# Scores of the fourth pair of windows one turn ahead, second normalisation later, in a fused window-attention and expert block

## The edit

The scores and logits of pair 3 are made in the turn before, at its end, as those of pairs 0 to 2 are; the first scores move ahead of the values of pair 2, and the up products are spread anew around the scores (2, 3, 4, 3 of them). The transposes of the second normalisation stand behind the query chunks 1 and 2 on TensorE, and their copy on ScalarE behind the copies of those. The last exponential stands behind the copies of `k2` and `q0`. VectorE makes the statistics of the second normalisation after the probabilities of pair 2; GpSimd takes the second `combine` before the root. The order of the `mm` banks (`FRONT`) follows.

```diff
--- before.py
+++ after.py
@@ -67,7 +67,7 @@
 VALUES = [f"v{n}" for n in range(PAIRS)]
 UPS = [f"up{n}" for n in range(UP)]
 PREP = ["T1", "k0", "k1", "k2", "q0", "v0", "q1", "q2", "v1", "v2", "v3"]
-FRONT = ["y", "T1", "k0", "k1", "k2", "q0", "T2", "v0", "q1", "q2", "gate", "v1", "v2", "v3"]
+FRONT = ["y", "T1", "k0", "k1", "k2", "q0", "v0", "q1", "q2", "T2", "v1", "gate", "v2", "v3"]
 TAIL = UPS
 FRONT_LAST = ["y", "T2", "gate"]
 FIRST_TURN = -2
@@ -531,7 +531,7 @@
             pe.wait_ge(mirror_step, 1)
             nc.tensor.transpose(ps_h[:, 0:N], posrT[:, :], mirrored[:, :]).then_inc(turned_pos, 1)
             pe.wait_ge(halved, 2)
-            for p in range(3):
+            for p in range(PAIRS):
                 scores(u, 0, p)
 
             def turn(d):
@@ -547,8 +547,6 @@
                 if prepared:
                     first_norm(u, d + 3)
                 down(0)
-                if attended:
-                    scores(made, d + 2, 3)
                 down(1)
                 if attended:
                     turn_probs(made, d + 2, 0)
@@ -562,36 +560,35 @@
                     queries(u, (0,))
                 if attended:
                     attend(made, d + 2, 1)
+                if prepared:
+                    values(u, 0)
+                down(2)
+                if attended:
+                    turn_probs(made, d + 2, 2)
+                if prepared:
+                    queries(u, (1, 2))
                 if up:
                     second_norm(u, d + 1)
-                if prepared:
-                    values(u, 0)
-                down(2)
-                if attended:
-                    turn_probs(made, d + 2, 2)
-                if prepared:
-                    queries(u, (1, 2))
                 if attended:
                     attend(made, d + 2, 2)
+                if prepared:
+                    values(u, 1)
                 if up:
                     gate_scores(u)
-                if prepared:
-                    values(u, 1)
                 down(3)
                 if attended:
                     turn_probs(made, d + 2, 3)
                 if prepared:
+                    scores(u, d + 3, 0)
                     values(u, 2)
-                if up:
-                    ffn_up(u, (0,))
                 if attended:
                     attend(made, d + 2, 3)
                 if prepared:
                     values(u, 3)
-                for p, ns in enumerate(((1, 2), (3, 4, 5), (6, 7, 8), (9, 10, 11))):
+                for p, ns in ((1, (0, 1)), (2, (2, 3, 4)), (3, (5, 6, 7, 8)), (4, (9, 10, 11))):
                     if up:
                         ffn_up(u, ns)
-                    if prepared and p < 3:
+                    if prepared and p < PAIRS:
                         scores(u, d + 3, p)
 
             turns(pe, turn)
@@ -724,35 +721,33 @@
                 if prepared:
                     chunk_copies(u, "k", k, (0, 1))
                 if attended:
-                    exponentials(d + 2, 3)
                     probT_copy(d + 2, 1)
                 if prepared:
                     chunk_copies(u, "k", k, (2,))
                     chunk_copies(u, "q", q, (0,))
+                if attended:
+                    exponentials(d + 2, 3)
+                if prepared:
+                    values_copy(u, 0, d + 3)
+                down(2)
+                if attended:
+                    probT_copy(d + 2, 2)
+                if prepared:
+                    chunk_copies(u, "q", q, (1, 2))
                 if up:
                     tT_copy(u)
                 if prepared:
-                    values_copy(u, 0, d + 3)
-                down(2)
-                if attended:
-                    probT_copy(d + 2, 2)
-                if prepared:
-                    chunk_copies(u, "q", q, (1, 2))
+                    values_copy(u, 1, d + 3)
                 if up:
                     gate_exponentials(u, d + 1)
-                if prepared:
-                    values_copy(u, 1, d + 3)
                 down(3)
                 if attended:
                     probT_copy(d + 2, 3)
                 if prepared:
                     values_copy(u, 2, d + 3)
-                if up:
-                    gelus(u, (0,))
-                if prepared:
                     values_copy(u, 3, d + 3)
                 if up:
-                    gelus(u, range(1, UP))
+                    gelus(u, range(UP))
 
             turns(act, turn)
             for e in range(E):
@@ -973,17 +968,17 @@
                     xT_low(u, d + 3)
                 if attended:
                     probabilities(d + 2, 1)
+                if attended:
+                    outputs_copy(d + 2, 0)
+                    probabilities(d + 2, 2)
                 if up:
                     norm_stats(x1, st2, mv2, stats2, mean2, d + 1)
                     centre(that, x1, mv2, mean2, centred2, d + 1)
                 if attended:
-                    logits(d + 2, 3)
-                    outputs_copy(d + 2, 0)
-                    probabilities(d + 2, 2)
+                    outputs_copy(d + 2, 1)
                 if up:
                     normalise(that, rs2, rstd2, centred2, that_done, d + 1)
                 if attended:
-                    outputs_copy(d + 2, 1)
                     probabilities(d + 2, 3)
                 if up:
                     tT_low(u, d + 1)
@@ -996,15 +991,16 @@
                 if up:
                     gate_logits(u, d + 1)
                     gate_weights(d + 1)
+                if prepared:
+                    logits(d + 3, 0)
                 if attended:
                     outputs_copy(d + 2, 3)
-                if prepared:
-                    logits(d + 3, 0)
                 if valid(d + 4):
                     normalise(xhat, rs1, rstd1, centred1, xhat_done, d + 4)
                 if prepared:
                     logits(d + 3, 1)
                     logits(d + 3, 2)
+                    logits(d + 3, 3)
 
             turns(dve, turn)
 
@@ -1056,11 +1052,10 @@
             def turn(d):
                 if valid(d):
                     combine(d, 0)
+                    combine(d, 1)
                 if valid(d + 1):
                     root(mv2, ve2, rs2, 1, mean2, var2, rstd2, d + 1)
                     copied(pool, Uses(d), "y")
-                if valid(d):
-                    combine(d, 1)
                 if valid(d + 2):
                     pool.wait_ge(xr_loaded, (d + 3) * 4 * 16)
                     residual_copy(d + 2)
```

More of the change, by code:

```diff
@@ L564, in turn @@
                     attend(made, d + 2, 1)
-                if up:
-                    second_norm(u, d + 1)
                 if prepared:
@@ L573, in turn @@
                     queries(u, (1, 2))
+                if up:
+                    second_norm(u, d + 1)
                 if attended:
                     attend(made, d + 2, 2)
+                if prepared:
+                    values(u, 1)
                 if up:
                     gate_scores(u)
-                if prepared:
-                    values(u, 1)
                 down(3)
@@ L731, in turn @@
                     chunk_copies(u, "q", q, (0,))
-                if up:
-                    tT_copy(u)
+                if attended:
+                    exponentials(d + 2, 3)
                 if prepared:
@@ L741, in turn @@
                 if up:
-                    gate_exponentials(u, d + 1)
+                    tT_copy(u)
                 if prepared:
                     values_copy(u, 1, d + 3)
+                if up:
+                    gate_exponentials(u, d + 1)
                 down(3)
```

## What the kernel has to compute

```python
def conv(x):                       # attention, on layer-normalised x
    x = roll(x, (-3, -3), axis=(1, 2))
    q, k, v = split(x @ w_qkv.T, 3)            # 7x7 windows, 12 heads of 32
    dots = einsum('bhwid,bhwjd->bhwij', q, k) * 32**-0.5 + pos_emb[rel] + shift_mask
    out = softmax(dots) @ v
    return roll(out @ w_out.T + b_out, (3, 3), axis=(1, 2))

def ffn(t):                        # on layer-normalised t
    probs = softmax(t @ gate_w + gate_b)       # 4 experts
    masked = probs * top2_mask(probs)
    masked = masked / (masked.sum(-1) + 1e-9)
    h = gelu(t @ w1[e] + b1[e])                # 96 -> 384, each expert e
    return sum_e masked[e] * (h @ w2[e] + b2[e])

x = x + conv(layernorm(x, eps=1e-6))
x = x + ffn(layernorm(x, eps=1e-5))
```

## The kernel as it stood

| | |
|---|---|
| time, median of 3 | 5029.12 us (4977.1 to 5048.8) |
| profiled execution, its own time | 4982.66 us |
| its span | 4980.9 us |
| mean granted TensorE clock | 0.966 |
| TensorE matmuls busy | 4600.7 us, 92% |
| VectorE busy | 3673.2 us, 74% |
| ScalarE busy | 2996.5 us, 60% |
| GpSimd busy | 2171.9 us, 44% |
| the DMAs `kd<-k`, issue to landing (median) | 2.9 us |

### Its profile

One profiled execution on the slowest core, in us unless ns is written; L12 is line 12 of the kernel. 1 busy time (PEld: TensorE's weight loads), 2 busy tenths in 40 slices (PEclk: granted clock), 3 DMA queues, 4 the chain that ended last, 5 costly groups with the idle time before them and its releaser, 6 DMA issues.

```text
span 4980.9 us, 169500 instructions
## 1 busy us (share of the span) xinstructions
PE 4600.7 (92%) x65156; PEld 3542.8 (71%) x65156; DVE 3673.2 (74%) x9383; ACT 2996.5 (60%) x6016; POOL 2171.9 (44%) x2444
## 2 busy tenths in 40 slices
PE   6999999999999999999999999999999999999998
PEld 4777777777777777777777777777777777777776
DVE  7777777777777777777777777777777777777775
ACT  4566566656665566556665666566656665666565
POOL 2444444444444444444444444444444444444444
PEclk9999999999999999999999999999999999999999
DMA  1111111111111111111111111111111111111110
GB/s 45 30 27 26 25 31 27 26 25 31 27 26 25 31 27 27 25 31 26 27 25 31 26 27 25 31 26 27 25 27 30 28 25 26 31 27 26 26 31 14
DMA packets 233689, 137.70 MB, mean 28 GB/s; under 512 B 183516, under 2 KB 233564, under 8 KB 233661
## 3 DMA queue, kind: packets, MB, share of 16 engines
q1 hardware_dynamic: 230760, 135.70, 11.2%
q10 hardware_dynamic: 2900, 1.61, 0.1%
HBM read 40.85 MB, written 19.27 MB: 12 GB/s over the span
## 4 chain that ended last, share of the span: by engine, by line
PE 64%; DVE 25%; issue 9%; DVEq 1%; POOL 0%; ACT 0%; DMA 0%; SPq 0%; POOLq 0%
PE mm L378 19%; PE mm L488 12%; PE ps_s L420 9%; PE mm L405 6%; PE mm L457 6%; DVE rowsum L816 5%; PE mm L447 4%; PE mm L431 4%; DVE that L783 3%; DVE prob L799 3%; DVE prob L820 2%; PE mm L389 2%; DVE rowmax L806 2%; DVE rowinv L818 2%; DVE st L766 2%
## 5 line engine op out<-in xcount | busy, mean ns | idle before, releaser
L1027 POOL TENSOR_TENSOR biased<-yb,b2s 128x384 f32<-128x384 f32 x512 | 519.2, 1014 | 2187.8 <-ACT yb L633 2187.8
L488 PE MATMUL mm<-w2s,hT 128*64 128x96 f32 x21504 | 1203.6, 257 | 2.8 <-ACT yb L633 2.7
L488 PEld LDWEIGHTS mm<-w2s,hT 128*64 128x64 f32 x21504 | 1149.1, 145 | 12.6 <-issue 3.8
L691 ACT ACTIVATE hT<-mm,drop 128x392 f32<-128x392 f32 x1536 | 811.3, 587 | 298.2 <-PE mm L378 293.4
L799 DVE SCALAR_TENSOR_TENSOR prob<-ps_s,score_scale,bias 128x392 f32<-128x392 f32 (+1 forms) x1024 | 486.5, 517 | 315.6 <-PE ps_s L420 315.6
L633 ACT ACTIVATE yb<-mm 128x384 f32<-128x384 f32 x512 | 251.2, 491 | 696.5 <-PE mm L488 696.5
L420 PE MATMUL ps_s<-kd,q 128*64 128x196 f32 x6144 | 640.3, 337 | 5.0 <-DVE prob L799 5.0
L447 PEld LDWEIGHTS mm<-probT,vd 128*64 128x64 f32 x12288 | 403.9, 138 | 325.5 <-ACT probT L633 276.1
L447 PE MATMUL mm<-probT,vd 128*64 128x49 f32 x12288 | 464.6, 225 | 146.0 <-ACT probT L633 144.1
L1033 POOL TENSOR_TENSOR weighted<-biased,gate 128x384 f32<-128x384 f32 x512 | 521.8, 1019 | 48.5
L420 PEld LDWEIGHTS ps_s<-kd,q 128*64 128x64 f32 x6144 | 418.6, 136 | 168.4 <-DVE prob L799 87.7
(11 more groups left out here) (126 smaller groups left out, 8017.8 us busy)
## 6 DMA issues: line engine op xcount, KB each, us to landing
kd<-k SPq DMA_DIRECT2D x512, 147.0 KB, 2.9
x_in<-in_x SPq DMA_DIRECT2D x384, 42.0 KB
xr<-in_x SPq DMA_DIRECT2D x384, 42.0 KB
out<-acc SPq DMA_DIRECT2D x384, 42.0 KB
x_in<-in_x SPq DMA_DIRECT2D x128, 21.0 KB
xr<-in_x SPq DMA_DIRECT2D x128, 21.0 KB
out<-acc SPq DMA_DIRECT2D x128, 21.0 KB
w1s<-in_w ACTq DMA_DIRECT2D x1, 576.0 KB
```

Of the source, the lines that this page charges most:

```text
L488: ins = nc.tensor.matmul(ps_h[SLOT * odd:SLOT * odd + SLOT, t * C:(t + 1) * C], hT[:, e * EC + j, at:at + SLOT], w2s[:, e * EC + j, :], st ...
L691: done(u, f"up{n}", nc.scalar.activation(hT[:, n, 0:T], ps[:, 0:T], ACT.Gelu, scale=drop[:, 1:2]))
L1027: nc.gpsimd.tensor_tensor(biased[:, :, :], yb[e % 2][:, :, :], b2s[:, e:e + 1, :].broadcast_to([128, TILES, C]), ALU.add).then_inc(biased_ ...
```

## On the chip

Change in run time: -0.5%.

The changed kernel takes 4963.51 us (4959.05 to 4967.1), the kernel before 4983.66 us (4970.19 to 5048.8), both medians of 41 runs; the ratio is 0.995, with a 95% interval of 0.994 to 0.9961. It is faster, but by 0.5% only. The first three runs of the kernel before, 5029.12 us in the median, stood high among its 41.

What follows compares the result with a forecast made beforehand. TensorE, busy for 92% of the span, was taken to bound the kernel; -2.6 us of old waits plus 1.4 us of new ones gave -1.2 us a turn, times 128 about -150 us: 4880 us, between 4770 and 4985.

Steps and rivals of the forecast that it cites:

- 1.4 us of new waiting: On TensorE, per turn: waiting 1 to 2 us for `kd` at the first scores, plus a few tenths before the gate scores.
- Both old waits: TensorE's waits for `that` (1.5 us) before the second normalisation's transposes and `probT` (1.1 us) before an attention product should go.
- The wait for `kd`: At the first scores, moved right behind down product 3, TensorE waits 1 to 2 us for the spread keys.
- The landing: The last piece of spread keys `kd`, landing at 2432.7 before the change, lands near 2434 after GpSimd's later residual copy.
- a few tenths before the gate scores: New TensorE wait ahead of the gate scores, a few tenths of a us a turn.
- a denser TensorE will not be granted more: Granted clock already falls to 0.86 in some 25 us stretches; with TensorE denser it gets no better.

## Review

### Why the prediction was wrong in size, and right in sign by luck

The prediction was 4880 us, 1.2 us less a turn: two waits of 2.6 us removed, 1.4 us of new waiting, at a clock no better than before. Measured were 4963.51 us against 4983.66 us, a ratio of 0.995. The turn at full clock did not become shorter but 0.82 us longer (38.20 against 37.38 us); the launch is slightly faster only because the clock recovered, which the prediction had ruled out. So the sign is luck. The starting point was off as well: 5029.12 us, the median of three runs, stood 45 us above that of 41, from which the same sum gives about 4830 us.

**The main cause.** With the scores of all four pairs behind the gate chain, VectorE sets the turn. The first logits start 25.40 us after the residual addition in the changed kernel and 28.26 us in the kernel before, but with the logits of four pairs behind that point instead of three the rest of the turn takes 12.79 instead of 9.12 us: 2.86 us gained, 3.67 lost. The rest took the same 12.8 to 12.9 us in every kernel with four pairs there, and the turn was the shorter the earlier the first logits started: with GpSimd's last combination held back they started at 24.79 us, and the turn took 37.56 us; with the scores of pair 3 moved alone at 23.79 us, and it took 36.65 us, less than the 37.38 us of the kernel before. Before the change VectorE had idled 2.47 us for the first scores; in the changed kernel it takes them 2.6 us after they are done.

**The parts of the change are good alone.** With the second normalisation moved alone the turn takes 36.19 us and the launch 0.9424 of the time before; with the scores of pair 3 moved alone 36.65 us and 0.9663; with the whole change 38.20 us and 0.995. The sum of the two gains would give 37.38 - 1.19 - 0.73 = 35.46 us, so 2.7 us a turn are lost in the whole change. Four waits of the change are missing in both halves: the first scores for `kd` (0.69 us), the later ones for VectorE's logits (0.81 + 0.16), the gate scores for `tT_low` (0.28), an up product for `oT` (0.23), 2.17 us together; TensorE's busy time in a turn is 0.3 us above that of the kernel before. With the normalisation's transposes late the gate chain runs beside GpSimd's last combination, in the whole change and in the run that moved them alone; but only in the whole change do early scores of pair 0 want the same VectorE, and their logits start 3.8 us after the scores did (2430.37 against 2426.58). Against the kernel with the scores moved alone they start 1.61 us later (25.40 against 23.79 us), and the turn is 1.55 us longer. That the two halves alone do this is not shown: the later statistics on VectorE and the new order on GpSimd stand in neither run. In the changed kernel VectorE idles 0.89 us for GpSimd's root before it finishes `that`, and the next probabilities take 1.42 us where they took 0.77, so this part may have its share.

**Both old waits removed: right but for 0.3 us.** The transposes of the normalisation wait 0.3 instead of 1.49 us, and the attention product of pair 1 not at all, where it had waited 1.08 us.

**The wait for `kd`: right in kind, too large in size, and not on the path.** Estimated were 1 to 2 us, measured 0.69. The landing was estimated well: 2434 - 2412.39 = 21.6 us behind the residual addition, and TensorE went on at 2426.58 - 2404.97 = 21.61 us. But TensorE got there only at 20.9 us and not at 18.6 to 19.6, with new waits of 0.58, 0.30 and 0.28 us ahead of it. With the key copies issued first this wait vanished, the next one, for VectorE's logits, grew from 0.81 to 1.57 us, and the turn stayed at 38.21 us.

**Missed: VectorE as the second bound.** This is the step that failed: the sum of new waits held `kd` and a few tenths before the gate scores, and put the wait for VectorE's logits at nothing. It measured 0.81 + 0.16 us a turn, and it was on the path where `kd` was not. The length of VectorE's steps was kept at the old value as well. In the late gate chain `above` takes 1.01 us and `above` plus `equal` 1.04 us, where a step of their size takes 0.22 us without GpSimd beside it. With GpSimd's last combination held back until these steps were done, the turn fell from 38.20 to 37.56 us and the launch from 4963.51 to 4885.29 us: 0.64 us a turn, the most that any one repair of the changed kernel gave back. The Trainium skill, page "SBUF — State Buffer", section "SBUF: two separate sides", says that a VectorE instruction with two SBUF inputs and a GpSimd instruction that reads SBUF exclude each other. These steps are of that kind, and the trace agrees: `above` ended at 2426.78 us, 0.09 us after the addition on GpSimd beside it.

**Missed: what the moved scores had covered.** Down products 0 and 1 use one bank. The scores of pair 3 stood between them while ScalarE emptied it; without them TensorE waits 0.58 us for `yb`. On the path is less: with the transposes of pair 0 put there, the wait went and the turn fell by 0.15 us.

**Wrong: "a denser TensorE will not be granted more" clock.** With the second normalisation alone moved TensorE was busy 95% of the time and had a granted clock of 0.998. In the change the mean granted clock rose from 0.966 to 0.997, half clock fell from 343 to 34 us. In the kernel before this had made the mean turn 38.39 - 37.38 = 1.0 us longer, which is more than the 0.8 us the change costs at full clock. That balance is the measured 0.5%.

### What to carry to other kernels

Price each half of a reordering by itself, then ask what both do to the engine that serves them; here two gains of 5.8% and 3.4% came to 0.5% in the whole change. Count what VectorE has to do between the point you bring forward and the end of the turn. When work moves later, look at what GpSimd runs at the new place, and lay the VectorE steps beside it at their slowed length; it counts only if something waits for them, and in the fastest kernel here nothing did. When TensorE's clock is not full, compare turns at full clock first and count the clock apart, and look for the single longest wait rather than for the sum of waits.

### What the runs showed of the hardware that was not expected

**In these kernels half clock went with the longest single wait of TensorE, not with its load.** Of eight kernels, the four whose longest steady wait is 1.35 to 1.57 us have 134 to 343 us of half clock; the four whose longest is 0.69 to 1.07 us have 24 to 37 us, all near the ends of the launch. The kernel with the busiest TensorE (95%) has the fewest. Two kernels with the same turn (38.20 and 38.21 us), the change with and without the key copies issued first, differ on TensorE mainly in this: waits of 0.69 and 0.81 us went with 34 us of half clock, one of 1.57 us with 135. In the four affected kernels 170 of 183 falls began close to the end of the long wait, from 1.1 us before it to 1.2 us after it, and with the key copies first, where the long wait stands at another place of the turn, the falls stood there too. One of them in the kernel before, where TensorE waited for `that` from 2308.21 to 2309.70 us (the stretch and its length, the busy time of TensorE, its weight loads, VectorE, ScalarE and GpSimd, the granted clock, the DMA share and GB/s):

```profile
2305.00:2308.50 3.50, 2.13 (x33) 1.32 (x30) 3.43 (x6) 2.08 (x5) 3.34 (x4) 1.00 0.00 0
2308.60:2315.40 6.80, 5.70 (x57) 5.22 (x58) 5.13 (x16) 1.46 (x3) 0.55 (x1) 0.50 0.42 100
2315.50:2319.00 3.50, 3.50 (x72) 2.79 (x72) 0.62 (x3) 1.99 (x5) 2.58 (x3) 1.00 0.05 14
```

Not every such wait brought a fall: the kernel before had 127 of them and 67 falls. Further to this, the kernel before with down product 1 ahead of the scores has the same longest wait and the same turn, but 210 instead of 343 us, so length is not all; it has 0.28 instead of 1.08 us for `probT` shortly before the long wait. The link rests on these comparisons; a wait of chosen length by itself was not tried. The Trainium skill, page "TensorE: Matmul & The Clock Gate", section "HAM oscillation — how this bites in real kernels", ties the fall to idle gaps longer than any steady one in these turns. Here falls come with waits of no more than 1.57 us, and the measurement decides.

**The granted clock spread the times of the kernel before.** Over 41 runs it took from 4970.19 to 5048.8 us, the changed one, with half clock only at its ends, from 4959.05 to 4967.1 us. Of 13 runs of the kernel before on another chip the fastest, 4994.52 us, had a granted clock of 0.964 and the slowest, 5059.24 us, one of 0.949. Half clock alone does not bring such a spread: with down product 1 ahead of the scores and 210 us of it, four runs lay within 2.1 us.

**VectorE's small two-input steps ended only when GpSimd's instruction beside them did.** They took 1.01 to 1.04 us (L878, L881) instead of 0.22 us, and the one started at 2425.77 us beside a GpSimd addition of 2425.70 to 2426.69 us ended 0.09 us after it. So the cost is what is left of GpSimd's instruction and no factor on VectorE's. Held back, GpSimd then met another step, which took 0.90 us in place of 0.17 (L883).

What stays open: the 0.34 us by which TensorE's busy time of a turn grew in the changed kernel for the same matmuls, how much of the loss belongs to the new orders on VectorE and GpSimd, and whether the wait for `kd` would be on the path once VectorE is relieved.
